# The routing gates of a group on VectorE ahead of the next group's output sums

## The chip, the cores and the metric

One core of a Trainium2 chip runs the whole kernel. The metric is device time in microseconds, the median of the runs shown. The engines have programs of their own, which run in order and wait for each other on semaphores: TensorE (PE, with PEld for its weight loads), VectorE (DVE), ScalarE (ACT), GpSimd (POOL) and the DMA queue of SyncE (SP).

## The reference

Two transformer layers over x of 16 x 128 x 256 float32 with a context of the same shape. Each layer adds a cross attention and a feed-forward part, both behind a layer norm. The first layer's feed-forward part is a mixture of 16 routed experts, two a token, and 2 shared ones. Its routing is what matters here:

```python
x = x + _L0_xattn_ref(_layernorm(x, axis=-1), mask_BxSx4224_bf0, ctx_2048, ctx_2048, ...)
x = x + _L0_ffn_ref(_layernorm(x, axis=-1), ...)
...
aff = jax.nn.sigmoid(jnp.einsum('bsd,de->bse', x, wa))
topk_p, topk_i = jax.lax.top_k(aff, K)
topk_p = topk_p / jnp.sum(topk_p, axis=-1, keepdims=True)
combine = jnp.sum(jax.nn.one_hot(topk_i, E, dtype=x.dtype) * topk_p[..., None], axis=2)
routed = jnp.einsum('bsed,bse->bsd', _experts_all(x, rg, rgb, rw1, rb1, rw2, rb2), combine)
```

The second layer is an attention with rotary positions and a feed-forward part with ternary weights; the change does not touch it.

## The kernel before

The 16 batches of 128 tokens are taken in four groups of four. An order written out by hand, the list PIECES, says which pieces of work follow each other; every engine walks the same list and emits only its own share of each piece. So a piece has a place in each engine's program, and a piece with work on one engine alone has a place on that engine alone. PIECES is front() (first layer's attention and routing), experts() and attention() (second layer).

In front(), pass g of the loop does the attention of group g and the first projections of group g + 1, and it carries the routing of group g - 1. The pieces, with TensorE's share first: xt and xt2 transpose a group's normed rows (ScalarE copies them from PSUM); q, k, v project; s makes the scores (VectorE takes maxima, L1444, ScalarE exponentials, L927); pt turns the weights; at weighs the values; o makes the output, which VectorE adds to the residual (the output sums, L1467) and takes statistics of (L1406, L1411). rows0 and rows1 are the layer norms before and after the attention (GpSimd makes the factors, VectorE the rows, L1419 and L1479; ScalarE a half of the rows in 16 bits, L942). kv1 makes the second layer's keys and values (VectorE L1537 and L1541, then GpSimd's splits, L803 to L811). high splits a part of the expert weights in two halves on ScalarE (L965, L967) and GpSimd (L823, two products of 128x768).

The routing: route multiplies the normed rows with wa, and ScalarE takes an exponential into el (L953). gates is all on VectorE (L1557 to L1588): sigmoid from el, the two largest of 16, their indices, weights, one-hot rows, counts, and at the end the running count cum (L1584 for the first group, L1587 else), which counts up the semaphore `counted`. rank on TensorE multiplies counts into ranks, and waits for the counts of its group:

```python
            def rank(g):
                ...
                room("rank", g)
                pe.wait_ge(counted, g + 1)
```

VectorE's gates begins with a wait for el:

```python
                dve.wait_ge(*empty("route", g))
                step(dve.tensor_scalar(el1[:], el[:], 1.0, None, ALU.add))
```

gates(0), gates(1) and gates(2) run in passes 1, 2 and 3 of front(); gates(3) runs among the experts. rank(g - 2) stands in pass g between q and xt2; rank(2) stands in experts() behind the first two hidden units. VectorE's last piece ahead of the experts' hidden(0) (L1652) is gates(2). Of an expert unit, hidden and split are on ScalarE and VectorE, down is TensorE's second product. Behind rank(3) VectorE makes the positions, GpSimd scatters the rows by them, and SyncE loads the scattered rows for the routed units.

Of the kernel before, what the change touches and what calls it, by code (L numbers as in the profile page):

```python
# [99 lines left out]
def front():  # L100

    p = [("rows0", 0), ("xt", 0), ("q", 0), ("rows0", 1), ("mags", 0), ("k", 0), ("mags", 1), ("mags", 2), ("s", 0), ("mags", 3)]
    mags = {(0, "v"): (4,), (0, "pt"): (5, 6), (0, "q"): (7, 8)}
    high = {(0, "kv1"): (0,), (1, "pt"): (1,), (1, "k"): (2,), (1, "gates"): (3,), (2, "pt"): (4,), (2, "k"): (5,), (2, "gates"): (6,),
            (3, "pt"): (7,), (3, "route"): (8,)}
    for g in range(NG):
        later = [("xt", g + 1)] if g + 1 < NG else []
        later += [("v", g), ("pt", g)]
        later += [("q", g + 1)] if g + 1 < NG else []
        later += [("rank", g - 2)] if g >= 2 else []  # L110
        later += [("xt2", g - 1)] if g else []
        later += [("at", g)]
        later += [("k", g + 1)] if g + 1 < NG else []
        later += [("scales",)] if g == 0 else []
        later += [("route", g - 1)] if g else []
        later += [("o", g)]
        later += [("rows0", g + 2)] if g + 2 < NG else []
        later += [("s", g + 1)] if g + 1 < NG else []
        later += [("rows1", g), ("kv1", g)]
        later += [("gates", g - 1)] if g else []  # L120
        for piece in later:
            p += [piece] + [("mags", n) for n in mags.get((g, piece[0]), ())] + [("high", n) for n in high.get((g, piece[0]), ())]
    return p
# [130 lines left out]


PIECES = front() + experts() + attention()

BANKS = 8
# [1638 lines left out]
```

## Time and profile before

| what | before |
|---|---|
| median of 3 runs | 776.46 us (774.72 to 780.43) |
| span of the profiled execution | 774.9 us |
| TensorE busy | 553.5 us, 71% of the span |
| VectorE busy | 475.4 us, 61% |
| ScalarE busy | 327.9 us, 42% |
| GpSimd busy | 250.4 us, 32% |

The profiled execution is one run, and times inside it count from its start; the median is over the runs shown. Busy shares are means over the whole span: the first layer's front() ends at about 178 us, the experts follow, and the second layer's attention fills the rest. A start and a length stand at the head of each line of a timeline; in square brackets is how long the engine had been idle and what ended that. PEclk is the granted TensorE clock as a share of 2.4 GHz.

### The profile page before, as it was taken

The page shows a single profiled execution, that of the slowest core. Times are in us where ns is not written, and L with a number is a line of the kernel's source. Part 1 is how long each engine was busy: PE and PEld are TensorE (multiplying, and loading weights), DVE is VectorE, ACT ScalarE, POOL GpSimd, SP SyncE. Part 2 cuts the span into 40 slices and gives each one's busy share as a digit, 9 for nine tenths or more (in the row PEclk, how much of TensorE's full clock was granted, in tenths as well). Part 3 has the DMA queues.
Part 4 walks back from the last instruction along what each step waited for, and adds up shares of the span by engine and source line. Part 5 has one row for each costly group of instructions (what it writes and reads, how often), then busy time and mean ns, then how long its engine had stood idle before and what let it go on. Part 6 is the DMA issues. An engine that isn't in the chain of part 4 may idle for free. (4 is left out here: it accounts for less than half of the span.)

```text
span 774.9 us, 11744 instructions
## 1 busy us (share of the span) xinstructions
PE 553.5 (71%) x4241; PEld 328.3 (42%) x4241; DVE 475.4 (61%) x1026; ACT 327.9 (42%) x488; POOL 250.4 (32%) x297
## 2 busy tenths in 40 slices
PE   3598979657886987413277677678676887686887
PEld 1376768546655766311032223234232343222454
DVE  2578383767743777647765786555875766760442
ACT  1023564434312665500044534434653548546622
POOL 2003663551674000135436044434433230000333
PEclk9799989787868998855576969779998999868999
DMA  9951165154125889226317102630025110101100
GB/s 266 282 160 54 39 208 183 38 117 105 69 89 166 169 189 210 98 57 85 63 44 136 25 19 54 119 63 19 28 47 121 27 44 3 33 3 32 31 28 27
DMA packets 97012, 68.73 MB, mean 89 GB/s; under 512 B 44265, under 2 KB 91003, under 8 KB 95995
## 3 DMA queue, kind: packets, MB, share of 16 engines
q1 hardware_dynamic: 91403, 56.18, 30.9%
q0 software_dynamic: 3504, 11.54, 5.2%
q8 instruction: 34, 0.56, 0.3%
q10 hardware_dynamic: 2048, 0.27, 0.3%
q14 instruction: 23, 0.19, 0.1%
HBM read 31.00 MB, written 24.38 MB: 71 GB/s over the span
## 5 line engine op out<-in xcount | busy, mean ns | idle before, releaser
L1785 DVE TENSOR_REDUCE M<-ps 128x2 f32<-128x512 f32 x256 | 163.4, 682 | 69.9 <-PE ps L1078 69.6
L1015 ACT ACTIVATE RW<-ps 128x1024 f32<-128x1024 f32 x128 | 128.2, 1025 | 130.9 <-PE ps L1078 112.5
L1078 PE MATMUL ps<-RS 128*128 128x128 f16 (+3 forms) x912 | 95.0, 265 | 29.3 <-issue 15.1
L1078 PEld LDWEIGHTS ps<-RS 128*128 128x128 f16 (+1 forms) x912 | 81.6, 130 | 43.1 <-issue 21.0
L1078 PE MATMUL ps<-RW,Vs 128*32 128x256 f32 x1024 | 83.4, 453 | 9.4 <-ACT wqkvo L1027 8.2
L1078 PE MATMUL ps<-RS,RW 48*128 48x256 bf16 (+1 forms) x448 | 57.7, 309 | 18.2 <-DVE M L1785 14.8
L1078 PE MATMUL ps<-tmp,xrow 48*128 48x256 bf16 x256 | 30.2, 319 | 40.1 <-DVE M L1785 31.3
L899 POOL TENSOR_TENSOR RS<-RS,RW 128x512 f16<-128x512 f32 x32 | 36.7, 1157 | 65.0 <-ACT RW L1063 65.0
L1078 PE MATMUL ps<-RW,RS 50*128 50x512 bf16 (+1 forms) x224 | 43.5, 389 | 9.8 <-DMA RW<-mlo 8.5
L1078 PEld LDWEIGHTS ps<-RS,RW 48*128 48x128 bf16 (+1 forms) x448 | 31.2, 105 | 44.2 <-DVE M L1785 20.6
L1078 PEld LDWEIGHTS ps<-RW,Vs 128*32 128x32 f32 x1024 | 30.0, 123 | 45.3 <-issue 21.0
L989 ACT ACTIVATE RS<-RS,fac 128x256 f16<-128x256 f32 x40 | 20.3, 507 | 46.9 <-DVE RS L1652 46.9
L1406 DVE BATCH_NORM_STATS2 stats<-acc 128x6 f32<-128x256 f32 x64 | 24.0, 417 | 22.6 <-DMA acc<-in_x 21.7
L850 POOL DMA_INDIRECT sorted_scratch<-xrow,pos x32 | 34.6, 1082 | 9.9 <-issue 9.5
L883 POOL TENSOR_TENSOR RS<-RS 128x256 f32<-128x256 f32 x16 | 11.7, 748 | 80.9 <-DMA RS<-inv_scratch 80.9
L823 POOL TENSOR_TENSOR RW<-tmp,RW 128x768 f16<-128x768 f32 x18 | 29.7, 1660 | 22.8 <-ACT RW L967 22.5
L1078 PEld LDWEIGHTS ps<-tmp,xrow 48*128 48x128 bf16 x256 | 9.5, 99 | 63.7 <-DVE M L1785 41.0
L1078 PE MATMUL ps<-RS,tern_gate 128*128 128x512 f16 x128 | 32.9, 379 | 4.7 <-DVE RS L1832 4.6
L866 POOL DMA_INDIRECT RW<-expert_scratch,pos x32 | 31.3, 978 | 15.2 <-issue 8.9
L1078 PE MATMUL ps<-RS,tern_up 128*128 128x512 f16 x128 | 32.9, 380 | 3.9 <-DVE RS L1823 3.8
L1078 PE MATMUL ps<-xrow,tmp 50*128 50x512 bf16 x128 | 27.9, 442 | 8.2 <-DMA xrow<-mlo 7.0
L1078 PE MATMUL ps<-RS,wq 128*128 128x256 f32 x32 | 14.5, 543 | 26.7 <-DVE RS L554 26.3
(225 smaller groups left out, 988.2 us busy)
## 6 DMA issues: line engine op xcount, KB each, us to landing
sorted_scratch<-zero SPq DMA_DIRECT2D x1, 6144.0 KB, 21.1
expert_scratch<-RS SPq DMA_DIRECT2D x24, 256.0 KB, 2.7
RW<-in_wg SPq DMA_DIRECT2D x6, 384.0 KB, 6.2
RW<-in_wu SPq DMA_DIRECT2D x6, 384.0 KB, 6.3
RW<-in_w SPq DMA_DIRECT2D x3, 768.0 KB, 7.3
q_scratch<-RS SPq DMA_DIRECT2D x12, 192.0 KB, 2.5
acc<-in_x SPq DMA_DIRECT2D x4, 512.0 KB, 7.5
RS<-in_ctxT SPq DMA_DIRECT2D x8, 256.0 KB, 4.7
```

What stands on the lines that cost most here:

```text
L823: pool.tensor_tensor(W_parts[:, experts, m, 1, :], scaled[:, h, :, :], W_parts[:, experts, m, 0, :], ALU.subtract)\
L850: pool.indirect_dma_start(xs, bass.IndirectOffsetOnAxis(pos[:, n:n + 1], 0), rows[:, n // 2, :], None)\
L866: pool.indirect_dma_start(yk[:, t % GB, k, :], None, ys, bass.IndirectOffsetOnAxis(pos[:, 2 * t + k:2 * t + k + 1], 0))\
L883: pool.tensor_tensor(num[:, j, :], num[:, j, :], den[:, j, :], ALU.mult).then_inc(normed, 1)
L899: pool.tensor_tensor(hlo[:, e, :], h_sb[:, e % 2, :], hhi[:, e, :], ALU.subtract).then_inc(h_lo, 1)
L989: act.activation(yhi[:, i % 2, :], y_sb[:, i % 2, :], ACT.Copy, scale=fac[:, 4:5]).then_inc(y_hi, 1)
L1015: act.activation(PT[:, k, :, :].rearrange("p i k -> p (i k)"), tile("st", n, 2), ACT.Exp, scale=float(HD) ** -0.5)\
L1078: return pe.matmul(out, lhsT, rhs, start=first, stop=last)
L1406: dve.bn_stats(stats[n % 2][:, t, :], acc[:, t, :]).then_inc(ln_stats[n % 2], 1)
L1785: dve.tensor_reduce(M[:, 2 * p + kv // 2, at:at + 2], tile("smax", 2 * n + i).rearrange("p (a b) -> p a b", a=2), AX.X, ALU.max).then_inc( ...
```

## The change

In front() the piece gates(g - 1) moves from the end of pass g to the place right behind route(g - 1), ahead of o(g). The pieces of high that were keyed to gates are keyed to kv1, the piece ahead of its old place. Nothing else changes.

```diff
--- before.py
+++ after.py
@@ -101,7 +101,7 @@
 
     p = [("rows0", 0), ("xt", 0), ("q", 0), ("rows0", 1), ("mags", 0), ("k", 0), ("mags", 1), ("mags", 2), ("s", 0), ("mags", 3)]
     mags = {(0, "v"): (4,), (0, "pt"): (5, 6), (0, "q"): (7, 8)}
-    high = {(0, "kv1"): (0,), (1, "pt"): (1,), (1, "k"): (2,), (1, "gates"): (3,), (2, "pt"): (4,), (2, "k"): (5,), (2, "gates"): (6,),
+    high = {(0, "kv1"): (0,), (1, "pt"): (1,), (1, "k"): (2,), (1, "kv1"): (3,), (2, "pt"): (4,), (2, "k"): (5,), (2, "kv1"): (6,),
             (3, "pt"): (7,), (3, "route"): (8,)}
     for g in range(NG):
         later = [("xt", g + 1)] if g + 1 < NG else []
@@ -112,12 +112,11 @@
         later += [("at", g)]
         later += [("k", g + 1)] if g + 1 < NG else []
         later += [("scales",)] if g == 0 else []
-        later += [("route", g - 1)] if g else []
+        later += [("route", g - 1), ("gates", g - 1)] if g else []
         later += [("o", g)]
         later += [("rows0", g + 2)] if g + 2 < NG else []
         later += [("s", g + 1)] if g + 1 < NG else []
         later += [("rows1", g), ("kv1", g)]
-        later += [("gates", g - 1)] if g else []
         for piece in later:
             p += [piece] + [("mags", n) for n in mags.get((g, piece[0]), ())] + [("high", n) for n in high.get((g, piece[0]), ())]
     return p
```

## Rows read from the trace of the kernel before

**Rows 1.** TensorE's timeline, start us, us, instruction [idle before <-releaser]: the rank products.

```profile
111.89 0.17 PE L1078 MATMUL ps<-cnt,below 128*128 128x16 bf16 x1 [3.74 <-DVE cum L1584]
...
147.20 0.17 PE L1078 MATMUL ps<-cum,ones 128*128 128x16 bf16 x1 [7.72 <-DVE cum L1587]
...
177.85 0.17 PE L1078 MATMUL ps<-cum,ones 128*128 128x16 bf16 x1 [12.46 <-DVE cum L1587]
```

**Rows 2.** VectorE's timeline: a product of gates(0), the first step of gates(2).

```profile
106.55 1.56 DVE L1570 TENSOR_TENSOR topw<-top,pinv 128x8 f32<-128x8 f32 x1
...
169.78 0.67 DVE L1557 TENSOR_SCALAR el<-el 128x64 f32<-128x64 f32 x1
```

**Rows 3.** VectorE's timeline: gates(3) among the experts, first step, cast, last step.

```profile
186.38 0.20 DVE L1557 TENSOR_SCALAR el<-el 128x64 f32<-128x64 f32 x1 [1.05 <-ACT el L953]
...
188.53 0.14 DVE L1569 CAST topf<-topi 128x8 f32<-128x8 uint32 x1
...
189.95 0.22 DVE L1588 TENSOR_TENSOR comb<-weighed 128x64 f32<-128x64 f32 x1
```

**Rows 4.** VectorE's timeline: o's sums with the idle time before, statistics behind them.

```profile
91.06 0.88 DVE L1467 SCALAR_TENSOR_TENSOR acc<-ps,rinv,acc 128x256 f32<-128x256 f32 x2 [2.81 <-PE ps L1078]
...
93.50 1.39 DVE L1406 BATCH_NORM_STATS2 stats<-acc 128x6 f32<-128x256 f32 x4
...
129.54 1.40 DVE L1406 BATCH_NORM_STATS2 stats<-acc 128x6 f32<-128x256 f32 x4
...
158.25 0.88 DVE L1467 SCALAR_TENSOR_TENSOR acc<-ps,rinv,acc 128x256 f32<-128x256 f32 x2 [8.46 <-PE ps L1078]
...
160.70 1.39 DVE L1406 BATCH_NORM_STATS2 stats<-acc 128x6 f32<-128x256 f32 x4
```

**Rows 5.** GpSimd's timeline: pairs of weight products (high) near route and gates.

```profile
87.79 3.34 POOL L823 TENSOR_TENSOR RW<-tmp,RW 128x768 f16<-128x768 f32 x2 [2.97 <-ACT RW L967]
...
106.45 3.36 POOL L823 TENSOR_TENSOR RW<-tmp,RW 128x768 f16<-128x768 f32 x2
...
122.45 3.34 POOL L823 TENSOR_TENSOR RW<-tmp,RW 128x768 f16<-128x768 f32 x2 [9.02 <-ACT RW L967]
...
158.36 3.35 POOL L823 TENSOR_TENSOR RW<-tmp,RW 128x768 f16<-128x768 f32 x2 [9.64 <-ACT RW L967]
```

**Rows 6.** ScalarE's timeline: el, and high(7) and a copy of xt2(2).

```profile
89.32 0.21 ACT L953 ACTIVATE el<-ps 128x64 f32<-128x64 f32 x1
...
125.20 0.22 ACT L953 ACTIVATE el<-ps 128x64 f32<-128x64 f32 x1 [1.13 <-PE ps L1078]
...
143.49 0.94 ACT L965 ACTIVATE tmp<-RW,sc 128x768 f32<-128x768 f32 x1 [4.81 <-POOL RW L823]
...
148.70 0.60 ACT L947 ACTIVATE RS<-ps 128x512 f32<-128x512 f32 x1 [1.71 <-PE ps L1090]
...
156.36 0.22 ACT L953 ACTIVATE el<-ps 128x64 f32<-128x64 f32 x1 [1.09 <-PE ps L1078]
```

**Rows 7.** TensorE's timeline: at(1), q(3), at(2), route(2).

```profile
80.26 3.74 PE L1078 MATMUL ps<-RS 128*128 128x128 f32 x32
...
104.45 3.70 PE L1078 MATMUL ps<-RS,wqkvo 128*128 128x512 f32 x8 [0.19 <-ACT RS L916]
...
114.30 5.74 PE L1078 MATMUL ps<-RS 128*128 128x128 f32 x32
...
154.47 1.86 PE L1078 MATMUL ps<-wa,RS 128*128 128x16 f32 x16
```

**Rows 8.** Busy time by stretch: PE (count), PEld, DVE, ACT, POOL, PEclk, DMA, GB/s.

```profile
142.00:144.00 2.00, 0.00 (x0) 0.00 (x0) 1.97 (x3) 0.51 (x1) 2.00 (x2) 0.60 0.35 98
```

**Rows 9.** VectorE's timeline: hidden(0), right behind gates(2).

```profile
177.76 0.48 DVE L1652 SCALAR_TENSOR_TENSOR RS<-ps,ubs,RS 128x256 f32<-128x256 f32 x1
```

**Rows 10.** TensorE's timeline: down(0), and the first routed unit.

```profile
179.96 1.49 PE L1078 MATMUL ps<-RW,RS 128*128 128x256 f16 x6
...
249.22 2.74 PE L1078 MATMUL ps<-RS 128*128 128x128 f16 x24 [5.87 <-DMA RS<-sorted_scratch]
```

## The prediction

> In what follows o(1) is the piece o of group 1, and pass g is one turn of the loop over g. gates(0), gates(1) and gates(2) are the three that move; they run in passes 1, 2 and 3. The old place is the end of a pass, the new one stands ahead of o(g).
>
> **What bounds the kernel now.** I read the page first, then the order of PIECES, then TensorE's idle time in the timeline. TensorE stops three times in the first layer: 3.74, 7.72 and 12.46 us, 23.9 in all, each time in front of a rank product, and each time what ends the wait is VectorE's cum, the last count that gates makes [rows 1]. rank(0) stands early in pass 2, while gates(0) stands at the end of pass 1: VectorE reaches it only behind the sums, the rows and the keys. So the stalls are real path, and what comes behind rank on TensorE (xt2, at, k) waits with it. VectorE's timeline gives the length of gates: gates(2) runs from 169.78 to 177.76, 8.0 us, while gates(3), among the experts, goes from 186.38 to 190.17, 3.8 us, for the same instructions [rows 2, 3, 9]. The difference is GpSimd: the product at L1570 lasts 1.56 in gates(0), beside GpSimd's weight products of 3.36 a pair, and the first step at L1557 0.67 in gates(2) against 0.20 in gates(3) [rows 2, 3, 5]. Some of its short steps wait for a GpSimd instruction to end.
>
> **The change, part by part.** It adds and removes no instruction and no DMA. The pieces called high keep their place on ScalarE and GpSimd, because gates has work on VectorE alone: behind kv1 or behind gates is one place in their programs. No PSUM bank moves. What changes is VectorE's order: gates now waits for el, the exponential behind route, and behind it on VectorE are queued o's four sums, their statistics, the next group's norm and maxima, rows1 and kv1. These release ScalarE's exponentials, its copies and the next group's transposes.
>
> The cover in the new place: VectorE idles ahead of o(3) for 8.46 us and ahead of o(1) for 2.81 [rows 4]. But el comes late in that time: it ends at 89.53, 125.42 and 156.58 [rows 6]. From there I replay each pass.
>
> *Pass 1.* el is there at 89.53, while GpSimd's pair runs from 87.79 to 91.13 [rows 5, 6]; the first step gets in at 91.2. The rest takes 3.6 (190.17 less 186.58), to 94.8 [rows 3]. Then the reciprocal of the row sums (0.2, an estimate from the short steps of [rows 3]) and four sums at 0.88 for two [rows 4], to 96.7. The statistics started at 93.50 [rows 4]: o(1) is 3.2 late. What is late next: maxima, ScalarE's exponentials and its copies, and through them q(3), which ScalarE's copy of xt(3) released at 104.45 with only 0.19 of wait [rows 7]; it moves to 107.65. Then the gain: q(3) takes 3.70, and rank(0) finds its counts. Between the starts of rank(0) and at(2) lay 2.41 at half clock [rows 1, 7]; I take 1.5 at full clock. at(2) took 5.74 and at(1) 3.74 [rows 7], so at(2) ends at 116.6 in place of 120.04: 3.4 earlier. If the clock falls in TensorE's new 2.9 us of idleness ahead of q(3), some 3 us of this is lost. The rows leave it open: in the old pass 3 TensorE's work ended at 139.48 (147.20 less 7.72), and by 142 to 144 the idleness had brought the granted clock from full (2.4 GHz) towards half (1.2 GHz), to a mean of 0.60 [rows 1, 8]: that gap went on for 7.72, this one ends at 2.9. I take full clock here.
>
> *Pass 2.* el moves from 125.42 to 122.0 at best. GpSimd's pair ended at 125.79 [rows 5]; it ends between 122.4 (moved in full) and 125.8 (not moved). I take 123.4, nearer the first, because ScalarE runs its work ahead of that pair back to back then, save one wait for GpSimd. Then 0.1, 3.6, 0.2 and 1.7 as above: o(2)'s sums end at 129.0 against 129.54, 0.5 early. Here the gain of pass 1 is used up.
>
> *Pass 3.* No gates stands behind kv1(2), so the copies of v(3) and pt(3) and rank(1) come at once, and at(3) ends some 10 us earlier. But ScalarE has high(7) ahead of its copies of xt2(2), and high(7) waited 4.81 for GpSimd until 143.49 [rows 6]; GpSimd had the key splits of kv1(2) first. That chain moves by pass 2's 0.5 only. ScalarE was free at 148.70 less 1.71, 146.99 [rows 6], now at 146.5. Its two copies of xt2(2), 0.60 each and a little overlapped (1.1, an estimate), last to 147.6, and route(2) follows, which started at 154.47 and took 1.86 [rows 7]. TensorE will have stood idle for nearly 4 us, as it had by 143.4 in that gap, so I take half clock, an estimate of 3.7, to 151.3; el(2) at 151.5. gates(2) now meets the pair of high(8), which began 1.78 and ended 5.13 after el [rows 5, 6]. The cast at L1569 comes 2.15 after the first step [rows 3], inside the first product; L1570 falls into the second; the 1.3 that follow (190.17 less 188.67, less 0.2 for L1570 itself) come behind it. That makes 6.5, between 3.8 (no meeting) and 8.0 (the old place). With 0.2 and 1.7 o(3)'s sums end at 159.9 against 160.70 [rows 4]: 0.8 early. Nothing of rows1(3) and kv1(3) changes, but hidden(0) stands right behind them: at 169.0 in place of 177.76, 8.8 early [rows 2, 9]. rank(2) and xt2(3), which stood between hidden(0) and down(0) on TensorE (179.96 less 177.76, 2.2), are then done; what is left is two VectorE steps of 0.48 and a copy between them, an estimate of 1.5 [rows 9, 10]. down(0) gains 9.5.
>
> The weighing of a rule. By the rows GpSimd loses nothing to gates: its pair took 3.36 beside gates(0) and 3.34 alone [rows 5]. The Trainium skill, SBUF — State Buffer, section Who interferes with whom, says that VectorE and GpSimd take one port pair as an exclusive lock for a whole instruction, and that whoever comes first blocks the other. That agrees with the 1.56 of [rows 2], and it speaks against the change: gates would also hold up GpSimd's products, which ScalarE's high waits for. By it each of six products could lose one 0.2 step of gates, 1.2 us, and the gain would be 8.3; by the rows it is 9.5.
>
> **The sum.** The 23.9 of stalls become 9.5: the rest goes into three gates of 5.3, 5.1 and 6.5 us behind el, minus what VectorE idled there. The profiled execution has a span of 774.9, to 765.4. The median of the runs is 776.46, 1.6 above it, and I forecast in that measure: 776.46 less 9.5, 767.0. The experts and the second layer move along whole: routed units wait for rows scattered by positions that gates(3) and rank(3) make, and TensorE still waited 5.87 for them [rows 10], so the chain through the positions is what counts, and it starts behind hidden(0).
>
> **The rivals.**
> *Forecast's own bounds.* With the clock down at q(3) and GpSimd's pair unmoved, o(2) ends 1.9 late in place of 0.5 early: the gain is 7.1. With route(2) at full clock it is 11.3. So 765 to 769.5.
> *More.* route(2) runs at full clock and gates(2) meets no GpSimd pair, 2.7 more: gain 14, 762.5. For it: the first pair begins 1.78 behind el, and gates needs 3.8. Against it: cast and product lie inside that.
> *Part.* The clock falls at q(3), and each gates takes up to 1.3 longer than I put, by meetings with GpSimd that I left out: 7.1 less three times 1.3 is 3. Gain 3 to 7: 769.5 to 773.5.
> *None.* The first layer ends early but the experts don't: the positions or a weight load hold them at the old time. Against it: the wait of 5.87 is on the scatter, which comes behind the positions. Time 776.
> *Slower.* One mechanism, the meeting with GpSimd in the new place, where o is queued behind it. At 8.0 a gates as in the old place, o(1) ends at 99.4, 5.9 late; q(3) starts at 110.4 behind 6 us of idleness, at half clock, and at(2) ends 2.0 late; o(2) 7.8 late; in pass 3 el at 159.8, o(3) at 169.7, 9.0 late, and hidden(0) at 178.8, 1.0 late: 777.5. It decides from about 7.7 us a gates. The lock of the skill's page is what could bring it about. Against it: el(0) and el(1) come near the end of a pair, with nothing behind it in the rows.
>
> **How the numbers follow.** Forecast 0.55, more 0.10, part 0.18, none 0.10, slower 0.07. The range goes from 762 to 773.5: forecast, part and most of more, 0.81. One per cent, 7.8 us, is about what a measurement tells from no change; below 768.7 is faster. Of the forecast 0.47 lies there, of part 0.03, and all of more: 0.60. Slower by 1% needs gates far over 8 us, 0.04. The rest is 0.36.
>
> **What would show it.** Right: no wait of TensorE for cum ahead of rank; gates of 4 to 7 us behind el; q(3) about 3 later; hidden(0) near 169 and down(0) near 170. A wait of TensorE for ScalarE's copy of xt2(2) ahead of route(2) should be the largest new one. Wrong: gates of 8 us in the new place, at half clock throughout; or hidden(0) early and the first routed unit not.

## The result and the profile after

| | before | changed |
|---|---|---|
| median | 780.43 us, 5 runs (774.72 to 784.28) | 770.62 us, 5 runs (769.96 to 776.92) |
| ratio, 95% interval | | 0.9892 [0.9851, 0.9934] |
| span of the profiled execution | 774.9 us | 775.2 us |
| that execution's own time | 776.46 us | 776.92 us, the highest of the five |

The change makes the kernel 1.1% faster: 0.0108 of 780.43 is 8.4 us, 5 to 12 by the interval. The ratio compares the faster runs of both kernels and isn't the quotient of the medians shown, which is 0.9874; of the executions profiled below, that of e3 counted among the slower ones. The first layer's gain is read in the traces; the span of the one profiled execution doesn't show it, and why is a question of its own below. Lines of the changed kernel have numbers one lower than before's (L1077 is before's L1078); in the experiments they shift by a few more.

TensorE's timeline of the changed kernel: q(3), rank(0), at(2), rank(1), at(3), route(2), rank(2), xt2(3), down(0) and the first routed unit.

```profile
107.65 3.70 PE L1077 MATMUL ps<-RS,wqkvo 128*128 128x512 f32 x8 [0.50 <-ACT RS L915]
111.19 0.17 PE L1077 MATMUL ps<-cnt,below 128*128 128x16 bf16 x1
112.35 3.74 PE L1077 MATMUL ps<-RS 128*128 128x128 f32 x32
135.36 0.17 PE L1077 MATMUL ps<-cum,ones 128*128 128x16 bf16 x1
139.36 3.81 PE L1077 MATMUL ps<-RS 128*128 128x128 f32 x32 [1.12 <-DVE RS L1455]
146.62 2.85 PE L1077 MATMUL ps<-wa,RS 128*128 128x16 f32 x16 [3.45 <-ACT RS L946]
160.83 0.17 PE L1077 MATMUL ps<-cum,ones 128*128 128x16 bf16 x1
166.71 1.97 PE L1089 MATMUL ps<-ident,RS 128*128 128x128 f32 x8 [5.38 <-DVE RS L1536]
168.49 1.47 PE L1077 MATMUL ps<-RW,RS 128*128 128x256 f16 x6
...
240.29 2.74 PE L1077 MATMUL ps<-RS 128*128 128x128 f16 x24 [8.97 <-DMA RS<-sorted_scratch]
```

The three waits for cum are gone: none of the rank products has a bracket now, where [rows 1] had 3.74, 7.72 and 12.46. at(2) runs at full clock (3.74 against 5.74 in [rows 7]). Two larger new waits have come, 3.45 for the copy of xt2(2) ahead of route(2) and 5.38 ahead of xt2(3), where rank(2)'s wait had hidden it.

VectorE's timeline of the changed kernel: the first step of each moved gates, the two steps that waited in gates(2), the statistics behind o's sums, hidden(0).

```profile
91.03 0.38 DVE L1556 TENSOR_SCALAR el<-el 128x64 f32<-128x64 f32 x1 [1.26 <-ACT el L952]
96.69 1.40 DVE L1405 BATCH_NORM_STATS2 stats<-acc 128x6 f32<-128x256 f32 x4
121.51 1.46 DVE L1556 TENSOR_SCALAR el<-el 128x64 f32<-128x64 f32 x1 [1.25 <-ACT el L952]
128.25 1.40 DVE L1405 BATCH_NORM_STATS2 stats<-acc 128x6 f32<-128x256 f32 x4
149.77 0.20 DVE L1556 TENSOR_SCALAR el<-el 128x64 f32<-128x64 f32 x1 [9.82 <-ACT el L952]
151.91 1.27 DVE L1568 CAST topf<-topi 128x8 f32<-128x8 uint32 x1
153.29 1.74 DVE L1572 TENSOR_TENSOR hot<-iota_e,topf 128x128 f32<-128x128 f32 x1
157.84 1.40 DVE L1405 BATCH_NORM_STATS2 stats<-acc 128x6 f32<-128x256 f32 x4
166.91 0.47 DVE L1651 SCALAR_TENSOR_TENSOR RS<-ps,ubs,RS 128x256 f32<-128x256 f32 x1
```

ScalarE's timeline (high(7), the copies of xt2(2), el(2)), and GpSimd's pairs near gates(1) and gates(2), changed kernel.

```profile
142.09 0.94 ACT L964 ACTIVATE tmp<-RW,sc 128x768 f32<-128x768 f32 x1 [4.81 <-POOL RW L822]
145.51 1.06 ACT L946 ACTIVATE RS<-ps 128x512 f32<-128x512 f32 x2
149.51 0.22 ACT L952 ACTIVATE el<-ps 128x64 f32<-128x64 f32 x1 [1.96 <-PE ps L1077]
...
119.58 3.34 POOL L822 TENSOR_TENSOR RW<-tmp,RW 128x768 f16<-128x768 f32 x2 [2.97 <-ACT RW L966]
...
151.51 3.37 POOL L822 TENSOR_TENSOR RW<-tmp,RW 128x768 f16<-128x768 f32 x2 [4.20 <-ACT RW L966]
```

el(1) ends at 121.47, and gates(1) runs to 126.56: its first step waits till GpSimd's pair is over (122.92). In pass 3 gates(2) runs from 149.77 to 156.14, 6.4 us: cast and one-hot product each wait for one of GpSimd's two products, which begin at 151.51. ScalarE's high(7) still waits 4.81 for GpSimd, and that sets the copies and with them route(2).

**Where the gain is, mark by mark.** In the changed profile the clock of 76 to 78 us was 0.50 where before had 1.00: q(2), which began at 75.77 and 75.85, took 5.39 us in place of 3.70, and the rest of pass 1 came 1.6 us later, before any moved work. So marks are counted from the first copy of k(2) on VectorE (85.75 before, 87.37 after), behind which the first moved gates stands. The last three columns are the difference to before, in three executions of the changed kernel (the two repeats are described below); forecast are the prediction's times less 85.75.

| mark, us behind that copy | before | forecast | changed | its repeat | second repeat |
|---|---|---|---|---|---|
| q(3) begins | 18.70 | +3.2 | +1.6 | +2.9 | +3.0 |
| at(2) ends | 34.29 | -3.4 | -5.6 | -2.5 | -4.2 |
| statistics of o(2) begin | 43.79 | -0.5 | -2.9 | -0.9 | -1.5 |
| el(2) ends | 70.83 | -5.1 | -8.5 | -5.7 | -8.0 |
| statistics of o(3) begin | 74.95 | -0.8 | -4.5 | -1.8 | -4.0 |
| hidden(0) | 92.01 | -8.8 | -12.5 | -9.8 | -11.9 |
| down(0) | 94.21 | -9.5 | -13.1 | -10.4 | -12.6 |
| positions | 112.19 | | -12.5 | -10.3 | -11.9 |
| first routed unit | 163.47 | -9.5 | -10.6 | -9.4 | -11.1 |
| last weight copy, end of the experts | 230.25 | -9.5 | -11.5 | -9.8 | -11.9 |

The gain holds through positions, routed units and the end of the experts: 9.4 to 12.5 us at each of them in all three executions.

**Where the profiled execution lost it.** Counted from the span's start, the changed execution is 9.9 us ahead at the end of the experts (306.08 against 316.00) and 5.7 ahead near 690 us, and it ends 0.3 behind. Busy time by stretch (columns as in [rows 8]), kernel before:

```profile
700.00:715.00 15.00, 8.51 (x84) 2.50 (x82) 0.00 (x0) 10.07 (x12) 1.42 (x2) 0.89 0.21 37
...
745.00:750.00 5.00, 2.91 (x15) 1.47 (x15) 3.14 (x8) 1.74 (x3) 0.00 (x0) 1.00 0.32 108
```

and the changed kernel:

```profile
700.00:715.00 15.00, 12.64 (x101) 4.10 (x98) 0.00 (x0) 9.09 (x11) 1.41 (x2) 0.54 0.08 19
...
745.00:750.00 5.00, 4.37 (x11) 1.64 (x12) 1.24 (x2) 0.69 (x1) 0.00 (x0) 0.50 0.32 108
```

The granted clock was 0.54 and 0.50 where before had 0.89 and 1.00; from 400 to 500 us, ahead of the mark near 690, it had been 0.71 against 0.78. Is that the change's doing, or does it come and go? That is the first experiment.

### The profile page after: what moved, and what is told of

Its sections match the earlier page's. It is cut to its first block and busy times, and to the rows that moved or that the text cites. A ratio compares the mean times of both kernels' runs of the same rounds, so it can differ in the third digit from the quotient of the medians.

```text
span 775.2 us, 11744 instructions
## 1 busy us (share of the span) xinstructions
PE 559.7 (72%) x4241; PEld 323.3 (42%) x4241; DVE 466.6 (60%) x1026; ACT 326.7 (42%) x488; POOL 249.6 (32%) x297
## 5 line engine op out<-in xcount | busy, mean ns | idle before, releaser
L1077 PE MATMUL ps<-RS 128*128 128x128 f16 (+3 forms) x912 | 89.2, 254 | 33.7 <-issue 15.1
L1077 PEld LDWEIGHTS ps<-RS 128*128 128x128 f16 (+1 forms) x912 | 75.0, 121 | 48.1 <-issue 23.0
L1077 PE MATMUL ps<-RW,Vs 128*32 128x256 f32 x1024 | 87.2, 470 | 9.6 <-ACT wqkvo L1026 8.4
L1077 PE MATMUL ps<-RS,RW 48*128 48x256 bf16 (+1 forms) x448 | 59.2, 315 | 18.6 <-DVE M L1784 14.6
L1077 PE MATMUL ps<-tmp,xrow 48*128 48x256 bf16 x256 | 31.6, 332 | 38.1 <-DVE M L1784 28.6
L1077 PEld LDWEIGHTS ps<-RS,RW 48*128 48x128 bf16 (+1 forms) x448 | 31.8, 106 | 45.9 <-DVE M L1784 21.9
L1077 PEld LDWEIGHTS ps<-RW,Vs 128*32 128x32 f32 x1024 | 30.9, 127 | 47.8 <-issue 23.0
L1077 PE MATMUL ps<-RW,RS 50*128 50x512 bf16 (+1 forms) x224 | 43.9, 396 | 9.4 <-DMA RW<-mlo 7.7
L1077 PE MATMUL ps<-RS,tern_up 128*128 128x512 f16 x128 | 34.7, 395 | 4.1 <-DVE RS L1822 4.1
L1077 PE MATMUL ps<-RS,tern_gate 128*128 128x512 f16 x128 | 34.3, 392 | 4.7 <-DVE RS L1831 4.6
L1077 PE MATMUL ps<-xrow,tmp 50*128 50x512 bf16 x128 | 30.2, 477 | 9.2 <-DMA xrow<-mlo 8.0
L1077 PEld LDWEIGHTS ps<-tmp,xrow 48*128 48x128 bf16 x256 | 9.9, 101 | 62.8 <-DVE M L1784 40.0
L1077 PE MATMUL ps<-RS,wqkvo 128*128 128x512 f32 x64 | 33.2, 671 | 1.8 <-ACT RS L915 1.8
L1831 DVE SCALAR_TENSOR_TENSOR RS<-ps,ffn_c,RS 128x512 f32<-128x512 f32 x32 | 23.2, 741 | 18.4 <-PE ps L1077 15.6
## 6 DMA issues: line engine op xcount, KB each, us to landing
RW<-in_w SPq DMA_DIRECT2D x3, 768.0 KB, 7.3
```

The source lines that it names most:

```text
L1077: return pe.matmul(out, lhsT, rhs, start=first, stop=last)
L1831: dve.scalar_tensor_tensor(out=h_sb[:, e % 2, :], in0=tile("gate4", n), scalar=ffn_c[:, 1:2], in1=s_sb[:, e % 2, :], op0=ALU.mult, op1=ALU ...
```

## The experiments

In the table, *to hidden(0)* is from the copy of k(2) to hidden(0), in which all that the change moves lies, and *the rest* from hidden(0) to the end of the span. The ratio is to runs of the kernel before on the same chip.

| kernel | to hidden(0) | the rest | median us (runs) | ratio, 95% |
|---|---|---|---|---|
| before | 92.01 | 597.1 | 780.43 (5) | |
| changed | 79.54 | 608.3 | 770.62 (5) | 0.9892 [0.9851, 0.9934] |
| e1_after_again | 82.26 | 600.0 | 772.60 (6) | 0.9882 [0.9816, 0.9948] |
| e2_only_gates2 | 85.58 | 602.3 | 774.93 (10) | 0.9957 [0.9916, 0.9999] |
| e3_only_gates01 | 86.30 | 607.8 | 777.66 (10) | 0.9942 [0.9897, 0.9986] |
| e4_rank_late | 92.59 | 605.6 | 784.04 (10) | 1.0035 [0.9994, 1.0076] |
| e5_high7_late | 80.47 | 602.2 | 768.06 (6) | 0.9832 [0.9767, 0.9897] |
| e6_pool_high8_late | 80.90 | 597.8 | 768.53 (6) | 0.9855 [0.9777, 0.9932] |
| e7_gates_behind_o | 84.55 | 598.6 | 771.82 (12) | 0.9902 [0.9863, 0.9941] |
| e8_before_again | 91.86 | 600.4 | 779.77 (1) | |
| e9_both_moved | 76.03 | 603.5 | 767.35 (6) | 0.9830 [0.9767, 0.9892] |
| e10_after_same_chip | 80.07 | 598.8 | 772.21 (6) | 0.9891 [0.9828, 0.9954] |

Before's median was 780.29 over 29 runs beside e1 to e4, 778.38 over 17 beside e5 to e8, 781.41 over 11 beside e9 and e10.

**The changed kernel again, no edit.** One theory: the end of the span wanders with the clock. The rival: the first layer's gain is given back later.

> The changed kernel once more, for a second profile. From the first copy of k(2) on VectorE to hidden(0) it took 92.0 us before the change and 79.5 behind it. Theory order (the gain is made in the first layer and is there in every run): 79.5 within 0.5 again, and the positions again 20.2 behind hidden(0). Theory clock (the end moves less than the first layer because the granted clock of the second layer wanders from run to run): the stretch from hidden(0) to the end of the span, 597.1 in the profile before and 608.3 in the profile after, comes out somewhere between, with half-clock stretches at other places. Rival (the gain is given back for a reason, by something that the earlier start collides with): that stretch is 608 again, with the same half-clock stretches. Time: 1.0 to 1.4 per cent under the kernel before.

The rest took 600.0 us in place of 608.3, in the same code, and the span is 768.0. Over all executions listed the rest lies between 597.1 and 608.3; three of the changed kernel have 608.3, 600.0 and 598.8, and two of the unchanged one 597.1 and 600.4. So the loss isn't bound to the change, and giving back falls. hidden(0), expected within 0.5 of 79.5, came at 82.26. TensorE's timeline of this run shows q(3) and route(2) slowed by the granted clock, 0.68 from 107.35 to 112.70 and 0.50 from 147.0 to 150.5, where the first profile had 1.00 and 0.66 at these products:

```profile
107.35 5.40 PE L1077 MATMUL ps<-RS,wqkvo 128*128 128x512 f32 x8 [0.50 <-ACT RS L915]
...
146.95 3.60 PE L1077 MATMUL ps<-wa,RS 128*128 128x16 f32 x16 [3.46 <-ACT RS L946]
```

That is 1.70 and 0.75 more than in the first profile. With gates(0)'s first step, which took 1.62 here against 0.38, and gates(1)'s, 0.38 against 1.46, it makes 2.6 of the 2.7 by which hidden(0) stands later here.

**gates(2) alone moves.** Against the kernel before, with high keyed as in the changed kernel; gates(0) and gates(1) stay at their pass's end.

```diff
-        later += [("route", g - 1)] if g else []
+        later += [("route", g - 1)] + [("gates", g - 1)] * (g == 3) if g else []
...
-        later += [("gates", g - 1)] if g else []
+        later += [("gates", g - 1)] if g in (1, 2) else []
```

> Only gates(2), in pass 3, stands in the new place; gates(0) and gates(1) stay at the end of their passes. Theory order: the stalls of TensorE ahead of rank(0) and rank(1) stay (3.7 and 7.7), el(2) comes as before, gates(2) meets GpSimd's pair and takes 6.3 to 6.5, o(3)'s sums end 4.2 later than before, and hidden(0) gains 8.0 less 4.2: 3.8, so 88.2 from the copy of k(2), with 92.0 before. Rival (the last gates, right ahead of hidden(0), is the whole matter): the full 12.5, 79.5. Time: 0.5 per cent under before.

TensorE's timeline of this kernel: the stalls ahead of rank(0) and rank(1) stay, rank(2)'s is gone.

```profile
112.86 0.17 PE L1078 MATMUL ps<-cnt,below 128*128 128x16 bf16 x1 [3.73 <-DVE cum L1584]
...
146.57 0.17 PE L1078 MATMUL ps<-cum,ones 128*128 128x16 bf16 x1 [7.71 <-DVE cum L1587]
```

hidden(0) comes 6.4 earlier than before, some 2.6 more than expected. Of that, 2.4 isn't gates: at(2) took 4.16 here and at(3) 4.50, where before had 5.74 and 5.32: behind the same stall the granted clock was back at 1.00 from 117 us on, and in before it was 0.50 until 118.

**gates(0) and gates(1) alone move.** The complement: `* (g < 3)` in the first line above and `if g == 3` in the second.

> Only gates(0) and gates(1) stand in the new place; gates(2) stays at the end of pass 3, right ahead of hidden(0). Theory order: rank(0) and rank(1) don't wait; route(2) and o(3) come as in the changed kernel, and o(3)'s sums don't wait for gates(2), so they end 1.8 earlier than there; then gates(2) costs its 8.0 ahead of hidden(0): 79.5 less 1.8 plus 8.0, 85.7 from the copy of k(2). Rival (gates(0) and gates(1) only shift work inside VectorE's chain and gain nothing, as my replay put it behind pass 2, 0.5 early): 91 to 92. Time: 0.8 per cent under before by the theory, no change by the rival.

86.30 against 85.7 expected: 5.7 earlier than before, and not 91 to 92 as the rival had it. TensorE's timeline has the one wait left, and q(3) as slow as in e1:

```profile
106.90 5.40 PE L1078 MATMUL ps<-RS,wqkvo 128*128 128x512 f32 x8 [0.49 <-ACT RS L916]
...
171.65 0.17 PE L1078 MATMUL ps<-cum,ones 128*128 128x16 bf16 x1 [12.45 <-DVE cum L1587]
```

The halves, 6.4 and 5.7, make 12.1; without the 2.4 that e2 owes to the clock they make 9.7, and e1, with the same slow q(3), had 9.8 for the whole. So in the traces each move is worth its part by itself; the intervals of both ratios end just under 1.

**rank goes later, gates stays.** From the kernel before: is the wait itself the price, so that TensorE need only do other work first? rank(g - 2) moves from ahead of xt2 to behind at(g).

```diff
-        later += [("rank", g - 2)] if g >= 2 else []
...
         later += [("at", g)]
+        later += [("rank", g - 2)] if g >= 2 else []
```

> The kernel before with gates in its old place, but rank(g - 2) in pass g moved behind at(g), so that TensorE doesn't stop for the counts ahead of xt2 and at. It tells the wait for the counts from VectorE's order. Theory order (what TensorE waits for is VectorE, which does gates ahead of the copies of v and pt): TensorE's waits move from rank to xt2 and at, at(2) starts at most 1 us earlier, hidden(0) stays behind gates(2): 90 to 92 from the copy of k(2). Rival (the wait of rank is the bound, and 3.7 and 7.7 us are to be had by taking it away): about 81. Time: within 0.3 per cent of before by the theory, 1.4 under by the rival.

TensorE's timeline of this kernel: the second tile of xt2(1), and at(3).

```profile
113.52 1.11 PE L1090 MATMUL ps<-ident,RS 128*128 128x128 f32 x4 [3.93 <-DVE RS L1450]
150.34 5.45 PE L1078 MATMUL ps<-RS 128*128 128x128 f32 x32 [8.77 <-DVE RS L1456]
```

The waits of [rows 1] only change their names: TensorE now stands for VectorE's copies of v (L1450) and of the turned weights (L1456), which queue behind gates; ahead of rank(2) it still waits 12.44. 92.59, a little over the 90 to 92 expected, and a ratio of 1.0035: nothing gained. What cost the time was gates in front of VectorE's other work, not rank's wait.

**gates behind o.** From the changed kernel: gates(g - 1) goes from ahead of o(g) to right behind it. No gates stands at the pass's end, but VectorE's idle time ahead of o stays unused.

```diff
-        later += [("route", g - 1), ("gates", g - 1)] if g else []
+        later += [("route", g - 1)] if g else []
         later += [("o", g)]
+        later += [("gates", g - 1)] if g else []
```

> The changed kernel with gates(g - 1) right behind o(g), in place of ahead of it: o's sums no longer wait, and what waits for gates are the next norm, the maxima and rows1. It tells the place ahead of o, in VectorE's idle time, from the mere move away from the end of the pass. Theory order: in pass 2 the maxima come about 2 later than in the changed kernel, in pass 3 rows1 waits for GpSimd anyway and little changes: hidden(0) 1 to 3 later, 81 to 85 from the copy of k(2). Rival (o is what must not wait): 2 to 4 earlier, since o's sums end 3 earlier in each pass, 76 to 79. Time: within 0.4 per cent of the changed kernel.

VectorE's timeline: the first and the last step of gates(0).

```profile
95.65 0.16 DVE L1557 TENSOR_SCALAR el<-el 128x64 f32<-128x64 f32 x1
...
99.18 0.22 DVE L1588 TENSOR_TENSOR comb<-weighed 128x64 f32<-128x64 f32 x1
```

Here gates(0) takes 3.75 and gates(2) 3.74, with no step waiting for GpSimd, and still hidden(0) comes 2.3 later than in the repeat of the changed kernel with the same slow q(3) (84.55 against 82.26), within the 81 to 85 expected and not the 76 to 79 of the rival. So most of the gain, 7.5 of 9.8, comes from leaving the pass's end, and the rest from the idle time ahead of o; route(2) was even 0.5 faster here (3.13 against 3.60), so the rest is if anything larger. The two ratios don't separate these two kernels (0.9902 and 0.9892).

Leaving the pass's end did two things at once, and no run parts them. VectorE's other work no longer queued behind gates, and gates itself became shorter: in the kernel before the three took 8.4, 8.4 and 8.0 us (from 103.50, 138.75 and 169.78), here 3.75, 3.76 and 3.74. A rival is left by that: gates at the pass's end, with GpSimd's work beside it moved away, would be over 4 us shorter each time, more than the 3.74 of the first stall in [rows 1], though less than the 7.72 and 12.46 of the others. Nobody ran it.

**High(7) behind route.** From the changed kernel: high(7) leaves ScalarE's way ahead of the copies of xt2(2).

```diff
-            (3, "pt"): (7,), (3, "route"): (8,)}
+            (3, "route"): (7, 8)}
```

> The changed kernel with high(7) moved on ScalarE and GpSimd from behind pt(3) to behind route(2), ahead of high(8). In the two profiles of the changed kernel TensorE waits 3.45 ahead of route(2) for ScalarE's copies of xt2(2), which stand behind high(7), and that waits 4.8 for GpSimd. Theory ScalarE (this chain is the largest wait left in the first layer): the wait ahead of route(2) goes, TensorE keeps its full clock there, el(2) comes about 5 earlier, gates(2) meets the pair of high(7) in place of that of high(8) and stays at 6.3, hidden(0) comes about 4 earlier: 75 to 78 from the copy of k(2), in place of 79.5 and 82.3. Rival (o(3) is held by something else, the wait ahead of route(2) only hides it): no change, 79 to 82. Time: 0.5 per cent under the changed kernel.

The wait ahead of route(2) is gone and el(2) comes 2.1 earlier than in the second repeat, whose q(3) and at(3) ran alike, but gates(2) takes 2.5 longer, and hidden(0) stands at 80.47 (80.07 there), not at 75 to 78. VectorE's timeline, gates(2) and o's sums, then GpSimd's:

```profile
146.43 0.20 DVE L1556 TENSOR_SCALAR el<-el 128x64 f32<-128x64 f32 x1 [6.84 <-ACT el L952]
148.56 1.28 DVE L1568 CAST topf<-topi 128x8 f32<-128x8 uint32 x1
149.88 1.67 DVE L1569 TENSOR_TENSOR topw<-top,pinv 128x8 f32<-128x8 f32 x1
152.04 1.62 DVE L1575 TENSOR_TENSOR weighed<-hot,topw 128x128 f32<-128x128 f32 x1
155.45 1.66 DVE L1466 SCALAR_TENSOR_TENSOR acc<-ps,rinv,acc 128x256 f32<-128x256 f32 x4
...
148.17 3.35 POOL L822 TENSOR_TENSOR RW<-tmp,RW 128x768 f16<-128x768 f32 x2 [4.93 <-ACT RW L966]
151.80 3.36 POOL L822 TENSOR_TENSOR RW<-tmp,RW 128x768 f16<-128x768 f32 x2 [0.28 <-ACT RW L966]
```

High(7)'s pair now falls into gates(2) as well: 146.43 to 155.3, 8.9 us, longer than the 8.0 of [rows 2, 9]. The length on which the Slower rival rested does occur in the new place, if both pairs fall there.

**GpSimd's part of high(8) later.** From the changed kernel: ScalarE's part stays, GpSimd's two products go behind its splits of kv1(3).

```diff
             def high(n, late=False):
+                if n == CHUNKS - 1 and not late:
+                    return
...
+                if g == NG - 1:
+                    high(CHUNKS - 1, True)
```

> The changed kernel with GpSimd's share of high(8), two products, moved behind the key splits of kv1(3); ScalarE's share stays. Theory port (gates(2) takes 6.3 in place of 3.8 because its cast and its one-hot product wait for GpSimd's pair): gates(2) takes 3.8, hidden(0) comes 2.5 earlier, 77 to 80 from the copy of k(2); the pair then stands beside the first expert units, where split's products have two inputs in SBUF, and costs up to 1 of it there. Rival (the long steps of gates(2) have another cause, the wait for o's product or VectorE itself): gates(2) stays at 6.3 and hidden(0) at 79.5 to 82.3. Time: 0.2 per cent under the changed kernel or none.

VectorE's timeline: first and last step of gates(2), o's second pair of sums, a split among the experts, the first step of gates(3); then GpSimd's: the memset behind the moved pair, which ran from 169.43 to 172.86.

```profile
150.40 0.20 DVE L1560 TENSOR_SCALAR el<-el 128x64 f32<-128x64 f32 x1 [10.56 <-ACT el L956]
...
153.97 0.22 DVE L1591 TENSOR_TENSOR comb<-weighed 128x64 f32<-128x64 f32 x1
...
156.34 0.87 DVE L1470 SCALAR_TENSOR_TENSOR acc<-ps,rinv,acc 128x256 f32<-128x256 f32 x2 [1.16 <-PE ps L1081]
...
171.63 1.50 DVE L1679 SCALAR_TENSOR_TENSOR RS<-RS,fac 128x256 f16<-128x256 f32 x1
173.17 1.60 DVE L1560 TENSOR_SCALAR el<-el 128x64 f32<-128x64 f32 x1
...
172.92 1.80 POOL L834 MEMSET tmp<- 128x2048 bf16 x1
```

gates(2) takes 3.8 us with no pair beside it, 6.4 with one, 8.9 with two, for the same instructions: that GpSimd's products set its length is shown. But of the 2.6 saved only 1.4 reaches hidden(0) (80.90 against 82.26 in the first repeat, with the same slow q(3) and route(2)), because o(3)'s second tile on TensorE came late. And the pair now meets the experts: the split lasts 1.50 against 0.48 without a meeting. The first step of gates(3), 1.60 against 0.20, ends with the memset that the pair has pushed back to this place.

**The kernel before again, no edit.**

> The kernel before once more, for a second profile. Theory order: from the first copy of k(2) to hidden(0) 92 again, within 2 for the clock behind the waits ahead of rank(0) and rank(1), and 3.7, 7.7 and 12.5 of wait ahead of the three rank products. Theory clock: the stretch from hidden(0) to the end differs from the 597.1 of the first profile by some us, without any change of the kernel.

The stalls come back as 3.73, 7.72 and 12.45, hidden(0) at 91.86: the first layer of before repeats within 0.2 us. The changed kernel's varies by 2.7, with the clock ahead of q(3) and route(2).

**Both moved: the lowest median.** The edit of e6, and high(7) behind at(3).

```diff
-            (3, "pt"): (7,), (3, "route"): (8,)}
+            (3, "at"): (7,), (3, "route"): (8,)}
```

> The changed kernel with both neighbours of gates(2) out of its way: high(7) behind at(3) on ScalarE and GpSimd, so that the copies of xt2(2) and at(3) stand ahead of it, and GpSimd's share of high(8) behind the key splits of kv1(3). Theory (port and ScalarE's order, both needed): the wait ahead of route(2) goes, so route(2) and o(3) keep more of their full clock; el(2) comes 2 to 3 earlier, its first step waits up to 1.6 for the second product of high(7), and the rest takes 3.6, so gates(2) ends 3.5 to 4.5 earlier than in the changed kernel: hidden(0) at 76 to 78 from the copy of k(2), in place of 79.5 and 82.3. Rival (ScalarE's high(7) now holds el(2) as long as it held xt2(2) before): 79 to 82. Time: 0.5 per cent under the changed kernel.

TensorE's route(2), then VectorE's gates(2), o's sums and hidden(0):

```profile
142.62 1.86 PE L1081 MATMUL ps<-wa,RS 128*128 128x16 f32 x16
...
146.96 1.63 DVE L1560 TENSOR_SCALAR el<-el 128x64 f32<-128x64 f32 x1 [7.41 <-ACT el L956]
...
152.31 1.66 DVE L1470 SCALAR_TENSOR_TENSOR acc<-ps,rinv,acc 128x256 f32<-128x256 f32 x4
...
162.96 0.47 DVE L1655 SCALAR_TENSOR_TENSOR RS<-ps,ubs,RS 128x256 f32<-128x256 f32 x1
```

route(2) has no wait and full clock, gates(2) takes 5.2, and hidden(0) stands at 76.03, 3.5 to 6.2 earlier than in the changed kernel. Up to the statistics of o(2) this execution goes like the first profile of the changed kernel (40.92 and 40.88), so 3.5 is the fair figure for the two moves, and the rest of the 6.2 is the clock's. 767.35 us beats before (0.9830, interval up to 0.9892). On the same chip the changed kernel had 772.21, 4.9 us more, but the intervals of the two ratios overlap, so that it beats the changed kernel isn't settled by times. Nor do the ratios follow hidden(0) that closely: e5 has 0.9832 with hidden(0) where the changed kernel has it.

**The changed kernel on that chip, no edit.**

> The changed kernel a third time, beside the version with both neighbours moved on the same chip. Theory order: hidden(0) at 79.5 to 82.3 from the copy of k(2), by whether the clock falls ahead of q(3); 1.0 to 1.4 per cent under the kernel before. Theory clock: from hidden(0) to the end between 597 and 608, at any place in it. Rival (the gain is lost behind the first layer): 605 or more.

80.07 to hidden(0), 598.8 for the rest, ratio 0.9891: the gain of the first layer and the ratio repeat on another chip.

## Why the prediction was right

**The sum.** Forecast was a gain of 9.5 us; the ratios give 8.4, 9.2 and 8.5 us (0.9892, 0.9882 and 0.9891 of their medians of before), the traces 9.8 to 11.9 at the end of the experts. 770.62 lies in the range. The 3.6 us between it and 767.0 is the base of the sum: the median of before that was at hand, 776.46 over 3 runs, was 780.43 over 5 and 778 to 781 in the later comparisons. 780.43 less 9.5 is 770.9. The "1.6 above" is only what one execution's time has over its span (1.7 to 1.8 in the other runs), and it held; mis-sized was the median, for which this one execution, 4.0 below 780.43, was taken. The gain itself was put too low in the traces: hidden(0) came 1.0 to 3.7 earlier than forecast in all three. That the ratios lie nearer to 9.5 lies within their intervals, and is no proof of the sizes.

**Stalls are real path.** Right: no wait for cum is left, and what comes behind rank moves. e4 sharpens it: TensorE's wait is where the delay shows, VectorE's order is where it arises.

**Pass 1.** The price, q(3) 3.2 later, was 2.9 and 3.0 in the repeats. In the first profile it was 1.6, since GpSimd's pair was nearly over when el(0) came: the first step lasted 0.38 there and 1.62 in the repeats. The question left open, whether the clock falls ahead of q(3), has both answers: q(3) took 3.70, 5.40 and 3.70 in the three executions. The bound put on it, 3 us, was too dear: with the clock down at(2) ends 2.5 earlier than before, not 0.4, because q(3) loses 1.7 and at(2) is back at full clock.

**Pass 2.** Forecast 0.5 early, measured 0.9, 1.5 and 2.9. el(1) to statistics, 7.0 forecast, took 6.8, 5.7 and 6.8. The 5.7 is the first repeat, where el(1) came so late that GpSimd's pair was nearly over (first step 0.38); in the other two, what differs was carried over from pass 1.

**Pass 3.** The chain through high(7), ScalarE's copies and route(2) is the one that came: 4.81 on GpSimd and 3.45 on TensorE. The size that failed is route(2)'s clock: 3.7 forecast, 2.85, 3.60 and 1.96 measured. From the statistics of o(2) to el(2), 22.5 forecast, it took 21.5, 22.2 and 20.6. gates(2) at 6.5 took 6.4, with one step waiting in each of GpSimd's two products as forecast. In the first profile and the first repeat the second to wait was the one-hot product, in the second repeat (L1569, 1.66) the product that the prediction named. From the statistics of o(3) to hidden(0), 17.06 less 8.0, it took 9.07 in all three.

**hidden(0) to down(0).** The extra 0.7 came as 0.6, but by another way: xt2(3) isn't done then, it waits 5.38 for VectorE and starts 0.2 ahead of hidden(0). The statement that ScalarE's copy ahead of route(2) would be the largest new wait was wrong by that; e10 has 7.88 at the same place, with no later hidden(0) for it, so it's idle time and not path.

**The weighed rule.** By the row, GpSimd loses nothing to gates; by the rule, gates would have held up its products, 1.2 us for three pairs. The pairs of [rows 5] took 3.34 to 3.36, and those beside the moved gates 3.34 and 3.37 in the changed kernel, 3.35 and 3.36 in e5. One pair can be set against itself: the one at 106.45 in [rows 5], 3.36 beside gates(0), took 3.25 in the changed kernel (at 109.63), where gates no longer stands beside it. So gates cost a pair some 0.1 us, not quite nothing and far from the 0.4 that the prediction reckoned by the rule. In the other direction gates(2) takes 3.8, 6.4 and 8.9 us beside none, one and two pairs (e6, the changed kernel, e5). The Trainium skill, SBUF — State Buffer, section Who interferes with whom, has the shared port pair locked for a whole instruction. These lengths agree with that: the steps that wait end about when one of GpSimd's products ends.

**The rivals.** *More* wanted route(2) at full clock and gates(2) without a meeting, and gave 14 us; e9 makes the first true and about halves the second (gates(2) 5.2, against 3.8 and 6.4), and is 16.0 earlier at hidden(0). *Part* needed longer gates: only one of three grew, to 6.4, as forecast. *None* falls with the first routed unit, 9.4 to 11.1 earlier, though it still waits 8.97 for its rows. *Slower* needed gates of 7.7; the changed kernel has 4.0 to 6.4 in its three executions.

**What stays open.** The last 600 us take 597 to 608 us from one execution to the next. In the two profiles compared above the lost time goes with a lower granted clock; what sets off that fall in one execution and not in another, no run here tells. How much of the gain is owed to VectorE's order and how much to gates being shorter, no run parts either.

## What to carry to other kernels

When TensorE waits for the last link of a small chain on VectorE, ask where that chain stands in VectorE's order before moving the waiting product: moving rank gained nothing, moving gates some 10 us in the traces. Put the chain where VectorE idles for another reason, count how late its input comes in that time, and look which GpSimd products will fall beside it there. And take the base of a sum from as many runs as there are: here its error, 4.0 us, was larger than that of the gain.

## What the runs showed of the hardware

The same gap ended in either clock. In e1 the idle times ahead of the weights' second tile and ahead of q(3) were 2.14 and 0.50, in e10 2.16 and 0.48, and q(3) took 5.40 at a mean granted clock of 0.68 and 3.70 at 1.00. at(3) did likewise behind gaps of 1.29 and 1.12 in the changed kernel (3.81 at 1.00) and 1.30 and 1.12 in e10 (5.44 at 0.68), whose TensorE timeline has:

```profile
106.43 3.70 PE L1077 MATMUL ps<-RS,wqkvo 128*128 128x512 f32 x8 [0.48 <-ACT RS L915]
...
138.16 5.44 PE L1077 MATMUL ps<-RS 128*128 128x128 f32 x32 [1.12 <-DVE RS L1455]
```

So a forecast of a gap of that length needs both clocks as its bounds.

In the kernel before, what made gates(2) long was not the product at L1570 but a cast. VectorE's timeline and GpSimd's, kernel before, old place:

```profile
172.39 3.95 DVE L1569 CAST topf<-topi 128x8 f32<-128x8 uint32 x1
...
172.76 1.80 POOL L831 MEMSET tmp<- 128x2048 bf16 x1
174.51 1.80 POOL L833 MEMSET RS<- 128x2048 bf16 x1
```

The cast ends with the second memset; 3.95 less the 0.14 of [rows 3] is 3.8 of the 4.2 us by which gates(2) was longer than gates(3). It does so in e8 and e3 too, with 3.94 each. That the memsets held it is read from the times alone; no run took them away.
